# Layer 1 of a two-layer attention kernel: TensorE's row-tiled and column-tiled blocks regrouped, transposes moved

**Trace summary.** How to read it: one execution, slowest core, us unless ns; L and a number is a source line. 1 busy time by engine, 2 the same in 40 slices (tenths; PEclk the granted TensorE clock), 3 DMA queues, 4 the chain that set the end, 5 groups by cost and what they waited for, 6 DMA issues and landing times.

```text
span 913.6 us, 28082 instructions
## 1 busy us (share of the span) xinstructions
PE 849.7 (93%) x10019; PEld 678.5 (74%) x10019; DVE 684.3 (75%) x1920; ACT 432.9 (47%) x1011; POOL 478.4 (52%) x972
## 2 busy tenths in 40 slices
PE   4999999988599996999999999999999999999964
PEld 3777777766498885778878778778788787787852
DVE  3788888784534565678888888888888888888866
ACT  2566665654155563344453544444544445445432
POOL 7567678875422225254655545646555456464331
PEclk9999999997799999999999999999999999999995
DMA  9566330001556550111211211212112112112120
GB/s 260 222 243 243 117 100 17 16 17 47 148 156 167 157 143 24 43 48 32 61 39 34 62 38 35 61 37 56 44 34 64 36 35 63 37 46 46 29 56 9
DMA packets 57979, 71.33 MB, mean 78 GB/s; under 512 B 8050, under 2 KB 34546, under 8 KB 57842
## 3 DMA queue, kind: packets, MB, share of 16 engines
q1 hardware_dynamic: 42546, 45.08, 19.1%
q10 hardware_dynamic: 13248, 20.26, 6.1%
q0 software_dynamic: 2048, 4.20, 1.5%
HBM read 45.13 MB, written 24.38 MB: 76 GB/s over the span
## 4 chain that ended last, share of the span: by engine, by line
PE 87%; DVE 6%; issue 2%; DMA 1%; ACT 1%; POOL 1%; SPq 0%; ACTq 0%; another core or an unknown queue 0%; DVEq 0%; POOLq 0%
PE psum L1700 8%; PE psum L1630 7%; PE psum L1717 7%; PE psum L1621 7%; PE psum L1679 6%; PE psum L1659 6%; PE psum L975 4%; PE psum L1705 4%; PE psum L965 3%; PE psum L1728 3%; PE psum L380 3%; PE psum L399 3%; PE psum L387 3%; PE psum L1690 2%; PE psum L371 2%
## 5 line engine op out<-in xcount | busy, mean ns | idle before, releaser
L1872 ACT ACTIVATE a_pT<-psum 128x512 f32<-128x512 f32 x128 | 69.5, 595 | 53.9 <-PE psum L1705 53.9
L1464 POOL TENSOR_TENSOR f_hd<-f_hmc,f_wmean 128x1 f32<-128x1 f32 x32 | 6.7, 211 | 151.1 <-DVE f_hr L2124 151.1
L667 DVE TENSOR_REDUCE l_mx<-psum 128x4 bf16<-128x512 f32 x128 | 81.6, 679 | 2.5 <-PE psum L371 1.3
L1630 PEld LDWEIGHTS psum<-a_cTm,a_Wk 128*128 128x128 f32 x512 | 61.9, 191 | 28.5 <-issue 27.2
L2011 DVE TENSOR_REDUCE a_mxf<-psum 128x4 f32<-128x512 f32 x128 | 80.9, 672 | 1.3 <-PE psum L1690 1.3
L502 ACT ACTIVATE l_pT<-psum 128x512 f32<-128x512 f32 x128 | 71.3, 598 | 14.0 <-PE psum L387 13.5
L1621 PEld LDWEIGHTS psum<-a_xT,a_Wq 128*128 128x128 f32 x512 | 64.4, 192 | 15.2 <-issue 14.4
L1630 PE MATMUL psum<-a_cTm,a_Wk 128*128 128x128 f32 x512 | 72.9, 286 | 1.9 <-POOL a_cTm L1421 1.1
L1700 PE MATMUL psum<-a_qT,a_kT 64*128 64x128 f32 x1024 | 74.4, 285 | 0.0
L1700 PEld LDWEIGHTS psum<-a_qT,a_kT 64*128 64x128 f32 x1024 | 62.1, 187 | 14.4 <-issue 14.0
L1679 PE MATMUL psum<-a_Wv,a_cTm 128*128 128x512 f32 x128 | 69.0, 621 | 1.3 <-DVE a_kT L1999 0.8
(11 more groups left out here) (300 smaller groups left out, 2217.1 us busy)
## 6 DMA issues: line engine op xcount, KB each, us to landing
sorted_x<-r_zeros ACTq DMA_DIRECT2D x12, 1408.0 KB, 6.1
a_r_all<-a_r_rows SPq DMA_DIRECT2D x64, 256.0 KB
e_w<-in_E_W1b SPq DMA_DIRECT2D x39, 258.0 KB, 2.7
e_xt<-sorted_x SPq DMA_DIRECT2D x39, 64.0 KB, 2.3
sorted_y<-e_yt ACTq DMA_DIRECT2D x39, 64.0 KB, 2.6
a_cin<-in_ctx SPq DMA_DIRECT2D x32, 64.0 KB
out<-f_x SPq DMA_DIRECT2D x32, 64.0 KB, 3.3
x_res<-in_x SPq DMA_DIRECT2D x1, 512.0 KB, 7.0
```

Source lines behind the costliest of these rows:

```text
L667: nc.vector.tensor_reduce(mx[:, s, Q4 * k:Q4 * k + Q4], maxp[k % 2].rearrange("p (h t) -> p h t", h=Q4), AX_X, ALU.max).then_inc(mx_ready, 1)
L1630: last = nc.tensor.matmul(bank[:, i * S:(i + 1) * S], Wk[:, 4 * half + i, :], cTm[:, b % 2, :], start=True, stop=True)
L1872: nc.scalar.activation(pT[:, 2 * half + e, :], tp[e], ACT.Exp, scale=SCALE).then_inc(exp_ready, 1)
```

**Old kernel.**

| | before |
|---|---|
| device time, median of 3 (lowest to highest) | 911.63 us (911.55 to 911.91) |
| span of the profiled execution, first to last instruction | 913.6 us |
| mean granted TensorE clock (share of full speed) | 0.976 |
| TensorE matmul (PE) busy | 849.7 us, 93% |
| TensorE weight load (PEld) busy | 678.5 us, 74% |
| VectorE (DVE) busy | 684.3 us, 75% |
| ScalarE (ACT) busy | 432.9 us, 47% |
| GpSimd (POOL) busy | 478.4 us, 52% |
| share of PE in the chain of waits that ended last | 87% |

**Task.**

```python
def _L1_xattn_ref(x, context, mask, ...):          # b=32, n=128, h=16, d=64
    xn, cn = _ln(x, ln1_s, ln1_b), _ln(context, lnc_s, lnc_b)
    q = xn @ Wq
    k, v = jnp.split(cn @ Wkv, 2, axis=-1)
    q, k, v = (to_heads(q), to_heads(k), to_heads(v))
    k, v = (null key and null value put in front of each)
    sim = jnp.einsum('bhid,bhjd->bhij', q * scale, k)
    attn = jax.nn.softmax(jnp.where(mfull, sim, max_neg), axis=-1)
    out = jnp.einsum('bhij,bhjd->bhid', attn, v)
    return _ln(out.transpose(0, 2, 1, 3).reshape(b, n, h * d) @ Wo, lno_s, lno_b)

def _L1_ffn_ref(x, w_gate, w_up, w_down):          # inner size 512
    gate = jax.nn.silu(_bitlinear(x, w_gate))      # _bitlinear quantises x per row to 8 bits, w to -1, 0, 1
    return _bitlinear(gate * _bitlinear(x, w_up), w_down)

x = x + _L1_xattn_ref(_layernorm(x), ctx_1024, mask, ...)
x = x + _L1_ffn_ref(_layernorm(x), w_gate, w_up, w_down)
```

**Patch.** On TensorE, `scores` is split into the score matmuls and `minus_max`. In the first half `minus_max` comes behind the scores as before; in the second it comes ahead of them and starts the accumulation. The transposes of x and context leave their place between `max_scores(b, 1)` and `scores(b, 0)`: they come at the end of the pass before, ahead of `output`, and go to another bank (`maxp[1]`, not `pa`). The transpose of the quantised x is separated from them and comes between `output` and `h_transposes`. The second `weighted` comes ahead of `sums`, not behind it. The waits, ScalarE's copies and VectorE's statistics and norms follow to new places in their lists. The arithmetic is the same but for the order of addition in the second half of the scores.

```diff
@@ -1251,12 +1251,13 @@
     ht, hq, hqT = fb("ht", [P, F]), fb("hq", [P, F], BF16), fb("hqT", [P, F], BF16)
     x4 = fb("x4", [P, 2, D])
 
-    w_in, p_set, nv_set, setup_done = sem("w_in"), sem("p_set"), sem("nv_set"), sem("setup_done")
+    w_in, p_set, setup_done = sem("w_in"), sem("p_set"), sem("setup_done")
     sa_done, sa_read = sem("sa_done"), sem("sa_read")
     cin_ld = [sem(f"cin_ld{s}") for s in range(2)]
     x2_ready, x2_stats = sem("x2_ready"), sem("x2_stats")
     pool_rs, rs_ready, c0_ready, xcn_ready = sem("pool_rs"), sem("rs_ready"), sem("c0_ready"), sem("xcn_ready")
     tr_done, xT_ready, cT_ready = sem("tr_done"), sem("xT_ready"), sem("cT_ready")
+    xqt_done = sem("xqt_done")
     cTm_ready, nkm_ready, sel_ready = sem("cTm_ready"), sem("nkm_ready"), sem("sel_ready")
     q_done, qT_ready, k_done, kT_ready = sem("q_done"), sem("qT_ready"), sem("k_done"), sem("kT_ready")
     v_done, v_ready = sem("v_done"), sem("v_ready")
@@ -1289,7 +1290,8 @@
     up_bank = {LAST: tp[1], LAST + 1: maxp[0], LAST + 2: tp[1]}
     xq_bank = {LAST + 1: op[0], LAST + 2: op[1]}
     gate_of, up_of = [[t.get(f, u) for f in range(B)] for t, u in ((gate_bank, pb), (up_bank, pa))]
-    xtp = [xq_bank.get(f, pa)[:, 3 * S:4 * S].bitcast(BF16)[:, 0:S] for f in range(B)]
+    xtp = [xq_bank.get(f, pb)[:, 3 * S:4 * S].bitcast(BF16)[:, 0:S] for f in range(B)]
+    xcp = [pa if b < 2 else maxp[1] for b in range(B)]
     htp = pb.bitcast(BF16)[:, 0:F]
 
     denP, nullP = maxp[0][:, 0:S], maxp[0][:, S:2 * S]
@@ -1468,7 +1470,7 @@
             wait(g, out_done, b - 1)
             nc.gpsimd.tensor_tensor(wT[:, b % 2, :], nullT[:], rT[:], ALU.mult).then_inc(wT_ready, 1)
 
-        g.wait_ge(setup_done, 1)
+        g.wait_ge(setup_done, 5)
         null_keys(0)
         first_context_rsqrt()
         g.wait_ge(*before[0])
@@ -1536,7 +1538,7 @@
                 for a in range(2):
                     first = a * (Q4 * P + NP * G) + j * Q4 * G
                     nc.vector.tensor_copy(nv_blocks[rows, first:first + 3 * (P + G) + 1:P + G],
-                                          nv_col[rows, :].broadcast_to([HD, Q4])).then_inc(nv_set, 1)
+                                          nv_col[rows, :].broadcast_to([HD, Q4])).then_inc(setup_done, 1)
 
         def tensor(self, pe, bank_free):
             pe.wait_ge(w_in, N_W)
@@ -1544,7 +1546,7 @@
             for p in range(NP):
                 h_ = 8 * (p // 4) + p % 4
                 nc.tensor.matmul(psum[:, 7, h_:h_ + 5:4], WqT[:, p, :], nk[:], start=True, stop=True)
-            pe.wait_ge(nv_set, 4)
+            pe.wait_ge(setup_done, 4)
             for p in range(NP):
                 last = nc.tensor.matmul(psum[:, 7, P:P + D], nv_blocks[:, p * P:(p + 1) * P], Wo[:, p, :],
                                         start=(p == 0), stop=(p == NP - 1))
@@ -1574,41 +1576,43 @@
 
     def tensor_part(pe):
         pe.wait_ge(*before[0])
-        pe.wait_ge(setup_done, 1)
+        pe.wait_ge(setup_done, 5)
 
         def first_transpose():
             pe.wait_ge(c0_ready, 1)
             nc.tensor.transpose(pa[:, S:2 * S], cn[:, 0, :], ident[:]).then_inc(tr_done, 1)
 
-        def transposes(n, b, f):
-            if b is not None:
-                pe.wait_ge(xcn_ready, b + 1)
-            if f is not None:
-                pe.wait_ge(xq_ready, f + 1)
-            if n == -1:
+        def transposes(b):
+            pe.wait_ge(xcn_ready, b + 1)
+            if b == 0:
                 pe.wait_ge(kT_ready, 1)
-            elif n == 0:
+            elif b == 1:
                 pe.wait_ge(v_ready, 2)
-            elif n == 1:
-                pe.wait_ge(kT_ready, 3)
-            elif n > B:
-                pe.wait_ge(oT_ready, 2 * (B - 1) + n - B)
-            elif n >= 2:
-                pe.wait_ge(o_stats, 3 * (n - 2) + 1)
-            if b is not None:
-                last = nc.tensor.transpose(pa[:, 0:S], xn[:, b % 2, :], ident[:])
-            if b is not None and b >= 1:
-                last = nc.tensor.transpose(pa[:, S:2 * S], cn[:, b % 2, :], ident[:])
-            if f is not None:
-                last = nc.tensor.transpose(xtp[f], xq[:], identb[:])
+            else:
+                pe.wait_ge(mxf_ready, 4 * (b - 1) + 2)
+            last = nc.tensor.transpose(xcp[b][:, 0:S], xn[:, b % 2, :], ident[:])
+            if b >= 1:
+                last = nc.tensor.transpose(xcp[b][:, S:2 * S], cn[:, b % 2, :], ident[:])
             last.then_inc(tr_done, 1)
+
+        def xq_transpose(f):
+            pe.wait_ge(xq_ready, f + 1)
+            if f < LAST:
+                pe.wait_ge(kT_ready, 2 * (f + 3) + 2)
+            elif f > LAST:
+                pe.wait_ge(oT_ready, 2 * (B - 1) + f - LAST)
+            nc.tensor.transpose(xtp[f], xq[:], identb[:]).then_inc(xqt_done, 1)
 
         def queries(b, half):
             bank = (pa, pb)[half]
             if half == 0:
                 pe.wait_ge(xT_ready, b + 1)
-                pe.wait_ge(cT_ready, b + 1)
-                wait(pe, xqT_ready, b - 3)
+                if b == 1:
+                    pe.wait_ge(cT_ready, 2)
+                elif b == 2:
+                    pe.wait_ge(kT_ready, 3)
+                elif b >= 3:
+                    pe.wait_ge(o_stats, 3 * (b - 3) + 1)
             elif b >= 4:
                 pe.wait_ge(gt_ready, b - 3)
             elif b >= 2:
@@ -1640,6 +1644,7 @@
                 pe.wait_ge(kT_ready, 2 * b)
             else:
                 pe.wait_ge(hqT_ready, b - 4)
+            wait(pe, xqT_ready, b - 3)
             nc.tensor.matmul(pb[:, SN], xT[:, b % 2, :], Wn[:], start=True, stop=True).then_inc(sn_done, 1)
 
         def weight_sums():
@@ -1650,7 +1655,7 @@
         def output(b):
             pe.wait_ge(oT_ready, 2 * b + 2)
             if b == B - 1:
-                pe.wait_ge(xqT_ready, b - 1)
+                pe.wait_ge(o_stats, 3 * (b - 1) + 1)
             elif b >= 2:
                 pe.wait_ge(h_ready, b - 1)
             else:
@@ -1675,7 +1680,7 @@
             elif b + 1 < B:
                 pe.wait_ge(kT_ready, 2 * (b + 1) + 1)
             else:
-                pe.wait_ge(xqT_ready, b - 2)
+                pe.wait_ge(o_stats, 3 * (b - 2) + 1)
             nc.tensor.matmul(bank, cTm[:, b % 2, :], Wv[:, 512 * half:512 * half + 512], start=True, stop=True).then_inc(v_done, 1)
 
         def max_scores(b, half):
@@ -1684,6 +1689,9 @@
             wait(pe, mxf_ready, 2 * (2 * b + half))
             if half == 1:
                 wait(pe, inverse_seq, 2 * b - 1)
+                if 1 <= b and b + 1 < B:
+                    pe.wait_ge(xT_ready, b + 2)
+                    pe.wait_ge(cT_ready, b + 2)
             for i in range(4):
                 for e in range(2):
                     r, p = slice(e * HD, (e + 1) * HD), 4 * half + i
@@ -1692,19 +1700,27 @@
             last.then_inc(max_done, 1)
 
         def scores(b, half):
-            pe.wait_ge(mx_ready, 2 * b + half + 1)
-            wait(pe, exp_ready, 2 * (2 * b + half))
+            if half == 0:
+                wait(pe, exp_ready, 4 * b)
             for i in range(4):
                 for e in range(2):
                     r, p = slice(e * HD, (e + 1) * HD), 4 * half + i
-                    nc.tensor.matmul(tp[e][:, i * S:(i + 1) * S], kT[r, b % 2, p, :], qT[r, b % 2, p, :],
-                                     start=(i == 0), stop=False, skip_group_check=True)
+                    last = nc.tensor.matmul(tp[e][:, i * S:(i + 1) * S], kT[r, b % 2, p, :], qT[r, b % 2, p, :],
+                                            start=(half == 0 and i == 0), stop=(half == 1 and i == 3), skip_group_check=True)
+            if half == 1:
+                last.then_inc(t_done, 1)
+
+        def minus_max(b, half):
+            pe.wait_ge(mx_ready, 2 * b + half + 1)
+            if half == 1:
+                pe.wait_ge(exp_ready, 4 * b + 2)
             for e in range(2):
                 for i in range(4):
                     hh = 8 * half + 4 * e + i
                     last = nc.tensor.matmul(tp[e][:, i * S:(i + 1) * S], mx[:, b % 2, hh:hh + 1].to_broadcast([P, P]), negI[:],
-                                            start=False, stop=(i == 3), skip_group_check=True)
-            last.then_inc(t_done, 1)
+                                            start=(half == 1 and i == 0), stop=(half == 0 and i == 3), skip_group_check=True)
+            if half == 0:
+                last.then_inc(t_done, 1)
 
         def weighted(b, half):
             pe.wait_ge(exp_ready, 4 * b + 2 * half + 2)
@@ -1767,6 +1783,8 @@
 
         def down(f):
             pe.wait_ge(hqT_ready, f + 1)
+            if LAST - 2 <= f < LAST:
+                pe.wait_ge(xqT_ready, f + 2)
             for c in range(FC):
                 last = nc.tensor.matmul(pb[:, 0:D], hqT[:, c * S:(c + 1) * S], wq[:, 2, c * D:(c + 1) * D],
                                         start=(c == 0), stop=(c == FC - 1))
@@ -1777,7 +1795,7 @@
         keys(0, 1)
```

(70 more changed lines are left out.)

**Estimate beforehand.** TensorE was taken to bound layer 1's passes. From 911.6 us, 29 us of saved switches came off and 6 us of new waiting came back, near 888 us, 8 times in 10 between 879 and 899.

**After the run.** Run time went down by 2.4%.

| | before | after |
|---|---|---|
| device time, median (lowest to highest) | 911.59 us (910.34 to 911.91) | 889.71 us (886.06 to 892.16) |
| ratio to before, 95% interval | | 0.9755 (0.9725 to 0.9786) |
| the profiled execution's own time, and its span | span 913.6 us | 892.16 us, span 890.4 us |
| mean granted TensorE clock of the profiled execution | 0.976 | 0.965 |
| a pass of layer 1, start of the sums to start of the next sums, once steady | 16.70 us | 15.95 us |

The kernel is 21.9 us faster by the medians and 23.2 us by the two spans. From the first sums of layer 1 to the last it took 880.00 - 366.48 = 513.52 us before and 857.18 - 366.05 = 491.13 us after, so 22.4 of the 23.2 us lie in the passes.

What follows compares the result with a forecast made beforehand.

Steps and rivals of the forecast that it cites:

- TensorE sets the end of each pass: 32 passes of layer 1: waits run through TensorE without a gap; only a shorter TensorE list or new wait moves the end.
- The price of a change: TensorE in layer 1: a switch of array use costs about 0.15 us; six fewer are 0.9 us a pass.
- What comes back: Hidden transposes: a new wait for GpSimd's rounding, behind the sums and ScalarE's copy, 0.2 us in 29 passes, 6 us.
- it would keep up: VectorE, 75% busy over the span, should still keep up.
- The way to a slower kernel: Rounding or VectorE's reordered norms over a microsecond later; 1.4 us waits in 29 passes, near 923 us; slower chance 0.05.
- 29 us less 6 us: Layer 1: 29 us saved by six fewer switches over 32 passes, less 6 us of waiting in 29 passes.

**Why the prediction was right.**

**The main cause.** The kernel became 21.9 us faster (911.59 to 889.71 us) because TensorE changes between full array, row tiles (two heads in the upper and lower 64 rows) and column tiles (two or four groups of columns) 7 times a pass instead of 13, the full-array transpose behind the sums counted, and each change costs it 0.10 to 0.20 us: a steady pass fell from 16.70 to 15.95 us, and the passes hold 22.4 of the 23.2 us between the two traced spans. This was shown directly: with the first half's scores and subtractions of the maximum in turn, two by two, which adds six changes and no instruction, the pass grew from 15.95 to 16.86 us, 0.15 us a change, and the kernel took 923.16 us, more than before. That it isn't the change of data type at the same boundaries was shown too: bfloat16 and float32 blocks in turn within row tiles cost 0.025 us a change. The Trainium skill, TensorEngine Tiling (Array Packing), section Key Properties, says that "Changing tiling mode (not just tile) drains the TensorE"; the 0.15 us a change between row tiles and full array agree, and so does the small cost of alternating inside one mode.

**TensorE sets the end of each pass.** The prediction said that TensorE goes from block to block without a gap, so that only its own list or a new wait counts. It held: TensorE's blocks shrank by 0.85 us in sum, one of them waits 0.10 us more, and the pass fell by 0.75 us, from 16.70 to 15.95.

**The price of a change.** The prediction took 0.15 us from the first transpose (0.26 us behind a row-tiled block, its twin 0.11) and 0.9 us for six. Measured were 0.85 us, 0.14 each on average, but not evenly: 0.15 for the transposes and 0.15 for the scores behind them, 0.10 for the subtraction and 0.11 for the maximum scores behind it, 0.14 in the weighted blocks, 0.20 in the keys behind them. The mean was right; that the one clean pair of twins lay so near to it was partly luck, as single changes cost 0.10 to 0.20 us.

**What comes back.** The prediction said that the hidden transposes would catch up with GpSimd's rounding, which hangs behind the sums through ScalarE's copy and scaling, and put the wait at 0.2 us. The mechanism is there, but the term was mis-sized: the wait is 0.10 us. The room of 0.75 us between the end of the rounding and the start of those transposes was read rightly. Set against the 0.9 us by which TensorE was to come to them sooner it leaves 0.15 us, which the prediction rounded up to 0.2. Counted from the first maximum scores of a pass, TensorE came to them 0.85 us sooner, the rounding ended 0.06 us sooner (15.50 us for 15.56), and they start 0.06 us behind its end: 0.85 - 0.75 - 0.06 + 0.06 = 0.10 us.

This wait decides what a part is worth. With the weighted blocks regrouped alone TensorE came 0.34 us sooner, but the rounding ended 0.72 us later (16.28 us), so the wait was 0.34 + 0.72 - 0.75 + 0.06 = 0.37 us and took back all of the 0.34 us (a pass of 16.73 us for 16.70, 912.8 us in all). With the transposes of x, context and the quantised x also moved, behind the keys and ahead of the hidden transposes, they give the rounding 0.28 us more time (0.11 + 0.11 + 0.06), and regrouping the weighted blocks was worth 0.24 us (16.19 to 15.95).

**VectorE.** The prediction held that it would keep up, and it did: with the shorter pass its busy time in 100 us rose only from 83.50 to 86.22 us. The way to a slower kernel, a rounding or a norm over a microsecond late, did not come about.

**The sum.** 29 us less 6 us were predicted, 888 us. 0.85 and 0.10 us over 32 and 29 passes are 27 and 3 us; the first and the last pass gain less (0.19 and 0.30 us), and the spans differ by 23.2 us, the medians by 21.9 us. The two terms were each too large, by 2 and 3 us, in opposite directions, so that part of the closeness of 888 to 889.7 us is luck.

**What to carry to other kernels.**

Where TensorE runs without a gap, count how often it changes between full array, row tiles and column tiles in a loop, and put blocks of the same kind side by side; the price can be read beforehand from two equal instructions in a row, of which the first follows on another kind. Then look for the chains that start at a block which has moved back, here from the sums over ScalarE and GpSimd to the hidden transposes: read their room in the timeline, from the end of the awaited work to the start of the instruction that waits, and count the hand-over with it (0.06 us here). Parts that are worth nothing alone can pay beside another part that gives such a chain more room.

**What the runs showed of the hardware that was not expected.**

- A change of array use has no single price: 0.10 us (full-array bfloat16 subtraction behind row-tiled scores) to 0.20 us (full-array float32 keys behind a column-tiled block).
- Alternating bfloat16 and float32 blocks inside row tiles was nearly free, 0.025 us a change.
- A matmul busy share of 100% in both kernels hid 0.85 us of a 16.70 us pass that changes of array use had taken: they lengthen the block behind them and show no idle time.
- The stages ahead of layer 1, in which these kernels differ by no more than a semaphore of the setup, vary from trace to trace: the expert stage's second matmul first ran at 249.8 us in the trace of before, at 245.0 us in that of after and at 239.3 us with the weighted blocks regrouped alone, and the mean granted clock between 200 and 250 us was 0.77 before and 0.83 after. A difference of two medians can be off by some microseconds (13 executions of the kernel before took 909.13 to 915.29 us), where the steady pass is exact to a few hundredths.
